# Value product of an attention step three ticks behind its score product instead of two

**Profiler page.** The page is one execution under the profiler, slowest core; times in us unless marked ns, Lnnn a source line. Parts: engine busy times, 40 slices in busy tenths (PEclk is TensorE's granted clock), DMA queues, the critical chain, the costliest instruction groups (busy, mean ns, idle before and its releaser), DMA issues.

```text
span 3076.5 us, 45597 instructions; the slowest of 8 cores (3066.1 to 3076.5 us)
## 1 busy us (share of the span) xinstructions
PE 2894.5 (94%) x13556; PEld 1304.5 (42%) x13556; DVE 1557.3 (51%) x2537; ACT 1204.2 (39%) x1661; POOL 328.3 (11%) x450
## 2 busy tenths in 40 slices
PE   3689899899899999999999989999999999999997
PEld 2344344344444444444444434444443444444442
DVE  5733674575476377377367367455534213213314
ACT  5620662563564465366266266255520000001000
POOL 0000011111101011110100000001111111111110
PEclk9899999999999999999999999999999999999997
DMA  9622244435444444442522312443448647745744
GB/s 272 218 41 42 39 62 62 69 43 74 51 60 63 62 69 62 63 59 45 83 48 47 49 28 35 119 152 140 149 168 272 216 181 260 236 182 197 245 188 154
DMA packets 109459, 354.36 MB, mean 115 GB/s; under 512 B 12456, under 2 KB 12456, under 8 KB 90024
## 3 DMA queue, kind: packets, MB, share of 16 engines
q1 hardware_dynamic: 62856, 266.45, 24.8%
q0 software_dynamic: 46368, 85.00, 21.8%
HBM read 388.14 MB, written 81.79 MB: 153 GB/s over the span
## 4 chain that ended last, share of the span: by engine, by line
PE 87%; DVE 5%; issue 3%; ACT 3%; DMA 2%; DVEq 0%; ACTq 0%; POOLq 0%; SPq 0%
PE bank L449 40%; PE bank L478 29%; PE bank L319 7%; PE bank L305 7%; DMA xs<-x 2%; ACT e L561 1%; PE bank L376 1%; DVE bst L672 1%; PE bank L384 1%; DVE t L707 1%; DVE t L705 1%; PE bank L327 1%; DVE t L704 1%; DVE q L752 1%; PE bank L292 0%
## 5 line engine op out<-in xcount | busy, mean ns | idle before, releaser
L449 PE MATMUL bank<-xnT,wb 128*128 128x512 bf16 x6144 | 1517.2, 383 | 18.4 <-ACT xnT L533 18.4
L561 ACT ACTIVATE e<-bank,small 128x512 bf16<-128x512 f32 x1088 | 841.6, 776 | 609.9 <-PE bank L305 491.2
L449 PEld LDWEIGHTS bank<-xnT,wb 128*128 128x128 bf16 x6144 | 601.5, 99 | 719.7 <-issue 38.8
L478 PE MATMUL bank<-aoT,wo 128*128 128x512 bf16 x3584 | 849.4, 380 | 0.0
L744 DVE TENSOR_TENSOR esum<-esum,e 128x512 fp32r<-128x512 f32 x840 | 580.7, 691 | 309.2 <-ACT e L561 254.7
L478 PEld LDWEIGHTS bank<-aoT,wo 128*128 128x128 bf16 x3584 | 345.0, 98 | 417.6 <-issue 17.3
L319 PE MATMUL bank<-e,vt 128*128 128x512 bf16 x1088 | 417.6, 384 | 75.2 <-DVE q L752 41.7
L305 PE MATMUL bank<-q,kt 128*128 128x512 bf16 x1088 | 417.1, 383 | 2.4 <-DVE q L720 2.3
L590 ACT ACTIVATE sq<-d 128x512 f32<-128x512 bf16 x124 | 77.8, 627 | 670.1 <-DVE d L791 670.1
L1015 POOL DMA_DIRECT2D wb<-wqkv x192 | 102.1, 533 | 1798.0 <-PE bank L449 1777.7
L765 DVE TENSOR_TENSOR h<-bank,h 128x512 f32<-128x512 f32 x128 | 88.0, 688 | 397.7 <-PE bank L478 396.8
(11 more groups left out here) (82 smaller groups left out, 1156.3 us busy)
## 6 DMA issues: line engine op xcount, KB each, us to landing
wo<-wos SPq DMA_DIRECT2D x128, 1024.0 KB, 6.1
wb<-wqkv POOLq DMA_DIRECT2D x192, 256.0 KB, 8.4
xs<-x SPq DMA_DIRECT2D x16, 2048.0 KB, 14.4
wos<-wo POOLq DMA_DIRECT2D x128, 256.0 KB, 11.3
h<-xt SPq DMA_DIRECT2D x128, 256.0 KB, 6.2
out<-h SPq DMA_DIRECT2D x128, 256.0 KB, 7.7
aod<-q SPq DMA_DIRECT2D x28, 512.0 KB, 2.7
aoT<-aod SPq DMA_DIRECT2D x4, 3584.0 KB, 16.5
```

Of the source, the lines that this page charges most:

```text
L449: m = nc.tensor.matmul(pbank[n % 2], wblk[blk_slot(b)][:, (ci % 8) * 128:(ci % 8 + 1) * 128], xchunk(g, ci), start=(ci == 0), stop=(ci == ...
L478: m = nc.tensor.matmul(pbank[u % 2], wob[u % NW][:, ci * 128:(ci + 1) * 128], src, start=(ci == 0), stop=(ci == NCH - 1))
L561: nc.scalar.activation(ering[step % 4][:, :], sbank[step % 2], AF.Exp, bias=cvals[:, 3:4], scale=cvals[:, 2:3]).then_inc(s_ex, 1)
```

**Old kernel.**

| what | value |
|---|---|
| time, median of 3 runs (lowest, highest) | 3134.03 us (3076.06, 3419.05) |
| the profiled execution's own time / its span | 3078.13 us / 3076.5 us |
| TensorE matmuls busy, mean granted clock | 2894.5 us (94%), 0.982 |
| VectorE / ScalarE busy | 1557.3 us (51%) / 1204.2 us (39%) |
| TensorE idle before the value product (line 319) | 75.2 us |
| TensorE idle before the score product (line 305) | 2.4 us |
| share of TensorE in the chain that ended last | 87% |

**Computes.**

```python
q = rope(layernorm(x) @ Wq); k = rope(layernorm(x) @ Wk); v = layernorm(x) @ Wv
scores = einsum('bkgqd,bkmd->bkgqm', qg, k) / sqrt(128)
attn = softmax(where(causal, scores, -inf))
out = einsum('bkgqm,bkmd->bkgqd', attn, v)
x = x + out @ Wo
x = x + lora_experts(layernorm(x))          # 4 experts of rank 16, two used per token
```

**Patch.** The value product of step s is issued at tick s+3, not at tick s+2. The order of everything else at a tick stays, as do the buffers and the number of ticks in a stage.

```diff
             if s in ONES_AT:
                 row_sums(k * NT + ONES_AT[s])
-            if 2 <= s < NSTEP + 2:
-                values(k * NSTEP + s - 2)
+            if 3 <= s < NSTEP + 3:
+                values(k * NSTEP + s - 3)
```

**After the run.** The kernel now needs 0.9% less time.

With the change the kernel took 3047.97 us (3047.66 to 3048.89). The ratio to the kernel before is 0.991, 95% interval 0.9887 to 0.9934: 0.9% faster, some 28 us against the fastest execution before (3076.06 us), where 40 us had been forecast. The median of 3134 us before includes executions that were disturbed on the chip; the ratio compares undisturbed ones.

The account below looks back on a forecast made before the run. The prediction took TensorE to bound the kernel: about 24 us from division waits and about 20 us from mask waits, some 44 us, less a few, made about 40 us off 3078, or 3038 us, range 3016 to 3068.

Parts of the forecast that it names:

- TensorE bounds the stretch, and VectorE's queue releases it: Where the change acts, TensorE is busy 94% of the span; its division and mask waits are released from VectorE's queue.
- Each division wait shrinks by a tick, 24 us in all: Ahead of the value product, 19 waits for an older tile's division, 41.7 us, each shrink by 1.29 us, about 24 us.
- The 21 mask waits give back about 20 us: Ahead of the value product, 21 waits for a diagonal mask, 30.3 us, some shorter than a tick, give back about 20 us.
- "a few" us: Part of the some 44 us gained that VectorE's backlog takes again at the next wait, leaving about 40 us.
- Shorter pauses also spare reduced clock: Stretches of reduced granted clock behind some TensorE waits also go: nearly all 72 us, about 3006 us; over 2% faster 0.11.
- The rival, a loss through buffers held longer,: Exponentials stall for buffers held a tick longer, making a loss; given little chance, slower by over 2% 0.04.

**Why the prediction was half right.**

The measured gain of about 28 us (0.9%) comes from the first value product of a tile, which waits until VectorE has divided the output of the tile before the last. A tick later (a tick is one score product with the matmuls around it, 1.1 to 1.3 us), it waits less, 22.5 us in all instead of 41.7, and the shorter pauses cost fewer falls of TensorE's clock. With the last, diagonal step of each tile put back to two ticks the kernel still took 3050.2 us against 3048.0 us; with only that diagonal step at three ticks it took 3073.8 us, a ratio to the kernel before of 0.9993 with an interval (0.9982 to 1.0004) that holds 1. So the extra tick of the diagonal steps, on which nearly half of the forecast stood, shows no gain by itself. That the forecast of 3038 us still lay within 10 us of the measured time is in part luck: it had some 18 us too much for the masks, and 12 us of clock that its sum left out made up for most of that.

**TensorE bounds the stretch, and VectorE's queue releases it.** Right. With two of the four operations of every rotary embedding left out of VectorE's queue the kernel took 3001.1 us, 47 us less than with the change alone; the waits at the row sums fell from 25.5 to 4.7 us.

**Each division wait shrinks by a tick, 24 us in all.** Right in kind, a little too large: the waits went from 41.7 to 22.5 us, which is 19.2 us. The two long ones of a stage went from 2.54 and 2.57 to 1.44 and 1.49 us, by 1.1 us each and not by the 1.29 us of the tick that the forecast took. That one holds four projection matmuls; a tick with three took 1.08 us (score products at 330.94 and 332.02 us in the kernel before).

**The 21 mask waits give back about 20 us.** This is the step that failed. The waits themselves went altogether, 30.3 us of them and another 3.1 us for exponentials. But VectorE, just out of a rotary embedding, has two things to do for the tile, mask and last addition, and TensorE asks for both: its value product needs the mask, its row sums need the addition. With the value product two ticks behind, the pause at the mask also covered the addition, and the row sums, three ticks behind, never waited. With the value product three ticks behind, the row sums come first in the same tick and stand for the addition: 25.7 us for VectorE and 5.4 us for ScalarE, which reads the sums' bank. So 33.4 us went and 31.1 us came, 2.3 us net. The forecast did allow for "a few" us, some 4 in its sum, that VectorE's backlog takes again "at the next wait", but it did not ask which other instruction of TensorE hangs on the same queue. That the row sums' tick decides is seen where row sums and divisions were asked for a tick later still: the waits for mask and addition fell to 1.3 us together, while the division waits grew to 51.0 us and the kernel took 3053.5 us.

**Shorter pauses also spare reduced clock.** The forecast had this as the way to a larger gain only. It did come in part. Before, the granted clock fell in most stages behind the second long division pause (2.57 to 2.61 us): over the 11 us behind one of them it averaged 0.84, four matmuls took 1.91 us instead of 1.03, and that is near the lower of its two levels, 1.2 instead of 2.4 GHz. With the change that pause is 1.49 us, and the clock reads 1.00 behind it. What the clock cost, summed over the stretches from 300 to 2300 us in which less than full speed was granted, fell from 23.8 to 12.0 us; five of the seven falls that are left stand behind the new pauses of 2.1 to 2.5 us at the row sums. The Trainium skill, TensorE: Matmul & The Clock Gate, section "A second HAM failure mode: psum-queue depth-cycling", says that short idle times between groups of matmuls, as a kernel goes round its PSUM banks, can make the clock swing between its two levels. The trace agrees in that the clock fell behind short pauses, fourteen times before and seven after.

So the sum should have read: 19 us of division waits, 2 us net of mask and row sums, 12 us of clock. That is 33 us, where the spans differ by 30. Which runs show it and which do not: that the diagonal part gives nothing by itself, and that the rest carries the gain, was measured by each alone; how the rest divides into shorter waits and clock was read from the traces, and no run separated the two. With the diagonal step alone at three ticks the waits and the clock would give 11 us and the span moved by 4; this difference stays open.

**The rival, a loss through buffers held longer,** did not come. ScalarE's exponentials stood 73.7 us for buffers that a value product still held in the kernel before, and 66.8 us with the change. And with all steps but the diagonal ones three ticks behind, no wait at the row sums was left, so the later release of the buffers is not what made that wait.

The Trainium skill, Perfetto Trace Analysis, section "Optimization Strategy", says that a gap that repeats on the engine that should be full can mean too few buffers. The division pauses are of that kind, since they come at the same places of every stage and hang on two output banks, but no run here gave the kernel a third, so this is not shown. The mask pauses before repeated as well (1.45 and 2.38 us in nearly every stage), and those follow the order of VectorE's queue.

**What to carry to other kernels.**

When a consumer is moved later to let a late producer catch up, look for every other instruction of the bounding engine that hangs on the same producer: the first one in program order inherits the wait, and a wait that shows zero in the profile may only be covered by the one ahead of it. Judge each kind of wait that a change touches by itself; here one half carried the gain and the other showed none by itself. Count a pause of the matmul engine with the granted clock of the microseconds behind it: the kernel with the diagonal steps put back to two ticks had longer waits in total than the one with the whole change (63.3 us against 53.6 us) and yet ran within 0.1% of it, since its clock cost 5.1 us and not 12.0.

**What the runs showed of the hardware.**

The falls of the clock followed single pauses, but the length of a pause did not decide alone. Behind the second long division pause of a stage (2.57 to 2.61 us) the kernel before lost 1.7 us in six of seven stages. In the other one the pause was 2.61 us and the clock read 1.00 from 1540 to 1552 us, behind it. It read 1.00 too behind a mask pause of 2.73 us that ended at 848.26 us. With the change the clock fell behind the longest row-sum pauses, of 2.06 to 2.48 us, in five of seven stages; of three pauses of 2.06 us one was followed by a fall and two were not. With two of the four operations of every rotary embedding left out, where no pause at the value product and the row sums exceeds 1.92 us, it did not fall between 300 and 2300 us. What decides between pauses of one length stays open.
